# Query and key stacks of a relative self-attention: one-hot matmuls in place of a DRAM round, two heads in two row halves

## The diff under test

The parts no longer go to DRAM. A constant matrix `pick` of zeros and ones, loaded on ScalarE's queue, takes from 32 rows of the parts (four heads) the rows of two heads into their slots, on TensorE, by accumulating over the three parts; the result is copied from PSUM to q_st and k_st as bf16. q_st and k_st now hold head e*8+a: two heads (e = 0, 1) in rows 0 to 47 and 64 to 111, with the shift in the six rows behind each, and queries in natural order instead of even and odd. Every matmul on the stacks takes one half of the rows, and gives one head for 128 queries. The relative scores are taken for both halves of the queries at once and come as 16 groups of 16 matmuls (near) and 4 of 32 (border), instead of 20 of 8. GpSimd cuts the table of relative keys, which VectorE did. The projections of V and of the cross keys and values go through bank 7 beside the maxima, and the two score tiles of a unit share each of its two banks, with the near sum and exponential first.

```diff
@@ projections, stacks (TensorE)
+            def stack(n):
+                (what, at), (g0, w) = CUTS[n // 4], STEPS[n % 4]
+                part = (q_part, k_part)[what == "k"]
+                if n == 0:
+                    pe.wait_ge(ld_pick, 16)
+                pe.wait_ge(parts_done, n // 4 + 1)
+                pair_free("stack", n)
+                bank = bank_of("stack", n)
+                for m in range(3):
+                    for t in range(2):
+                        r = slice(32 * (g0 + t), 32 * (g0 + t) + 32)
+                        last = mm(ps[:, bank + t, :], pick[r, what == "k", m, w, :], part[r, at, m, :],
+                                  start=(m == 0), stop=(m == 2))
...
             def relative(n):
...
-                for e in range(8):
-                    k = 8 * part + e if part < 8 else EXTRA[f] + 8 * (part - 8) + e
-                    at = T_MID - 2 * k + (0 if part < 8 else (P, -P)[f])
-                    last = mm(ps[:, bank + e // 4, e % 4 * P:(e % 4 + 1) * P], table[:, at:at + P],
-                              q_st[:, f, :, :, k, :].rearrange("p e h b -> p (e h) b"), start=True, stop=True)
-                last.then_inc(rel_ready, 1)
+                if n < REL_NEAR:
+                    for x in range(8):
+                        i = 8 * n + x
+                        for e in range(E):
+                            r = half_rows(e, N_PROD)
+                            last = mm(ps[:, bank + e, :].rearrange("p (f x m) -> p f x m", f=2, x=8)[:, :, x, :],
+                                      table[r, T_MID - i:T_MID - i + P],
+                                      q_st[r, :, :, i, :].rearrange("p f a b -> p (f a) b"), start=True, stop=True)
...
+                else:
+                    f, part = (n - REL_NEAR) // 2, (n - REL_NEAR) % 2
+                    for x in range(16):
...
+                            last = mm(ps[:, bank + e, x * 32:(x + 1) * 32], table[r, at:at + P],
+                                      q_st[r, f, :, i, :], start=True, stop=True)
...
             def natural(u):
...
-                    for e in range(2):
-                        h = K4 * g + 2 * pair + e
-                        for ip in range(2):
-                            last = mm(ps[ip * BLK:(ip + 1) * BLK, n % 2, e * S:(e + 1) * S], q_st[:, f, ip, h, :, b],
-                                      k_st[:, b // 2, h, b % 2, :], start=True, stop=True)
+                    for t in range(2):
+                        a = 2 * g + t
+                        last = mm(ps[:, e, t * S:(t + 1) * S], q_st[r, f, a, :, b], k_st[r, b // 2, a, b % 2, :],
+                                  start=True, stop=True)
                     last.then_inc(nat_ready, 1)
...
-                for k in range(K4):
-                    for ip in range(2):
-                        last = mm(ps[ip * BLK:(ip + 1) * BLK, 2, k * 66:k * 66 + 66], q_st[:, f, ip, K4 * g + k, :, b],
-                                  table[:, T_MID - MAX_REL:T_MID - MAX_REL + 66], start=True, stop=True)
+                for t in range(2):
+                    last = mm(ps[:, 2, t * E * N_DIST:(t + 1) * E * N_DIST], q_st[0:BLK + N_PROD, f, 2 * g + t, :, b],
+                              dist[0:BLK + N_PROD].rearrange("p e r -> p (e r)"), start=True, stop=True)
...
             def scores(q):
...
-                for jh, at, done in ((1 - f, bank + 1, other_ready), (f, bank, near_ready)):
-                    for k in range(K4):
-                        h = K4 * g + k
-                        last = mm(ps[:, at, k * P:(k + 1) * P], k_st[:, b // 2, h, b % 2, jh * P:(jh + 1) * P],
-                                  queries(f, b, h), start=True, stop=True)
-                    last.then_inc(done, 1)
+                for c, jh in ((1, f), (0, 1 - f)):
+                    for t in range(2):
+                        a = 2 * g + t
+                        for e in range(E):
+                            r = half_rows(e, N_PROD + N_SHIFT)
+                            last = mm(ps[:, bank + e, (2 * t + c) * P:(2 * t + c + 1) * P],
+                                      k_st[r, b // 2, a, b % 2, jh * P:(jh + 1) * P], q_st[r, f, a, :, b],
+                                      start=True, stop=True)
+                            if c == 0 and t == 1:
+                                last.then_inc(score_ready, 1)
...
@@ ScalarE
+            act.dma_start(pick[:].rearrange("p q m w c -> p (q m w c)").bitcast(F32), picks).then_inc(ld_pick, 16)
...
+            def copy_stack(n):
+                act.wait_ge(stack_ready, 2 * (STACK_ORDER.index(n) + 1))
+                bank = bank_of("stack", n)
+                run(stack_target(n), ps[:, bank:bank + 2, :], ACT.Copy).then_inc(stacked_act, 1)
...
             def probabilities(q):
                 f, b, g = unit(q)
+                act.wait_ge(near_added, q + 1)
+                tile = near_tile(f, b, g)
+                run(tile, tile, ACT.Exp, scale=float(DK) ** -0.5).then_inc(exp_near, 1)
                 act.wait_ge(other_added, q + 1)
...
@@ VectorE
-            for f in range(2):
-                v.memset(q_st[:, f].rearrange("p e h b k -> p (e h b k)").bitcast(F32), 0.0).then_inc(zeros_set, 1)
...
@@ SyncE: the round through q_way and k_way is gone; the constant rows of the shift are placed in k_st
+            for half in range(2):
+                for n in range(4):
+                    stacked(sp, 4 * K_CUT[half] + n)
+                for e in range(E):
+                    sp.dma_start(k_st[BLK * e + N_PROD:BLK * e + N_PROD + N_SHIFT, half].rearrange(
+                                     "r a b j -> r (a b) j").bitcast(F32),
+                                 shift_rows.unsqueeze(1).to_broadcast([N_SHIFT, 2 * A, S // 2])).then_inc(ld_pattern, 16)
```

More of the change, by code:

```diff
@@ L60 @@
 SLIDE = 192 * DK
+N_DIST = 66
 PASSES = [(0, 0), (0, 1), (1, 0)]
[L63 to L66, removed]
+SECOND, THIRD = P, P + 1
+ROUND = P + 2
+FAR = P + 6
+SEL = P + 8
 CON = SEL + K4 * VC
@@ L74 @@
 AHEAD = 20
-REL_GROUPS = 10
-REL_FIRST = 2
-RV_AT = {17: (0, 0), 18: (0, 1)}
-PAIRS = [("rel", n) for n in range(2 * REL_GROUPS)]
+CUTS = [("q", 0), ("k", 0), ("k", 1), ("q", 1)]
+Q_CUT, K_CUT, CUT_BANK = (0, 3), (1, 2), (1, 0, 2, 7)
+STEPS = [(0, 0), (0, 1), (2, 0), (2, 1)]
+STACK_ORDER = [0, 1, 4, 5, 2, 3, 6, 7] + list(range(8, 16))
+STACKED_BY_DVE = (4, 5)
+REL_NEAR, REL_GROUPS = 16, 20
+RV_AT = {17: (0, 0), 18: (0, 1)}
+STARTUP = [("stack", _n) for _n in STACK_ORDER[:8]]
+WITH_MAXIMA = {0: [], 1: []}
+_later = [("stack", _n) for _n in STACK_ORDER[8:]] + [("rel", _n) for _n in range(REL_GROUPS)]
+for _u in range(2, AHEAD):
+    WITH_MAXIMA[_u] = [_later.pop(0) for _n in range(min(len(_later), 1 + _u % 2 + (_u > 16)))]
+assert not _later
+PAIRS = STARTUP + [item for _u in range(AHEAD) for item in WITH_MAXIMA[_u]]
 for _q in range(UNITS):
@@ L173, in build @@
         with ExitStack() as life:
-            k_st = sb("k_st", [P, 2, H, 2, S], BF16, stack=life)
+            q_st = sb("q_st", [P, 2, A, P, B], BF16, stack=life)
+            k_st = sb("k_st", [P, 2, A, 2, S], BF16, stack=life)
             V_RUN = 4 * B * H * VC
@@ L257, in build, with half_rows, scored, stack_target @@
         NORMS = [(0, 0), (1, 0), (0, 1), (1, 1), (2, 0), (2, 1)]
-        def queries(f, b, h):
-            return q_st[:, f, :, h, :, b]
+        def half_rows(e, n):
+            return slice(BLK * e, BLK * e + n)
         def near_tile(f, b, g):
-            return R[f][:].rearrange("p (h b) i -> p b h i", b=B)[:, b, K4 * g:K4 * g + K4, :]
+            return R[f][:].rearrange("p (e a b) i -> p b e a i", e=E, a=A)[:, b, :, 2 * g:2 * g + 2, :]
         def border_tile(f, b, g):
-            return Rx[f][:].rearrange("p (h b) e i -> p b h e i", b=B)[:, b, K4 * g:K4 * g + K4]
+            return Rx[f][:, b, :, 2 * g:2 * g + 2, :]
+        def scored(q):
+            bank = bank_of("unit", q)
+            return ps[:, bank:bank + 2, :].rearrange("p e (a c i) -> p e a c i", a=2, c=2)
+        def stack_target(n):
+            (what, at), (g, w) = CUTS[n // 4], STEPS[n % 4]
+            heads = slice(2 * g + w, 2 * g + w + 3, 2)
+            if what == "q":
+                return q_st[:, at, heads].rearrange("p a i b -> p a (i b)")
+            return k_st[:, at, heads].rearrange("p a b j -> p a (b j)")
         block = ctx.enter_context(nc.Block())
@@ L330, in place_shift @@
             def place_shift(f):
                 sp.wait_ge(negm_cut, B * (f + 1))
[L332 to L339, removed]
+                sp.dma_start(m_way[f].rearrange("m c t -> c m t"),
+                             mt[:].rearrange("c m i b -> c m (i b)")).then_inc(shift_out[f], 16)
@@ new lines, in far_scores, with project_values @@
+            def far_scores(f):
+                pe.wait_ge(q32_copied, f + 1)
+                if f == 0:
+                    pe.wait_ge(ld_blk, 16)
+                for b in range(B):
```

(91 more changed lines are left out.)

472 lines of the change are left out of this document (240 added, 232 removed).

## The program it belongs to

```python
B, S, H, dk = 4, 256, 16, 8                                   # D_MODEL = 128, MAX_REL = 32
Q, K, V = ((x @ W.T).reshape(B, S, H, dk) for W in (Wq, Wk, Wv))
rel_idx = jnp.clip(pos[None, :] - pos[:, None], -32, 32) + 32
rel_k, rel_v = rel_k_emb[rel_idx], rel_v_emb[rel_idx]         # [i, j, d]
scores = jnp.einsum('bihd,bjhd->bhij', Q, K) * inv_sqrt_dk
scores = scores + jnp.einsum('bihd,ijd->bhij', Q, rel_k) * inv_sqrt_dk
attn = softmax(scores)
ctx = jnp.einsum('bhij,bjhd->bihd', attn, V) + jnp.einsum('bhij,ijd->bihd', attn, rel_v)
x = layernorm(x + ctx.reshape(B, S, 128) @ Wo.T + b_o)
x = layernorm(x + cross_attention(x, ctx_1024, mask))         # one head, 256 x 256 scores for each b
h = silu(lin(x, w1)) * lin(x, w2)                             # 128 -> 512, all f32
x = layernorm(x + lin(gelu(lin(gelu(lin(h, h1)), h2)), w3))
```

## The kernel as it stood

| | |
|---|---|
| time, median of 3 | 280.05 us (279.05 to 280.34) |
| the profiled execution | 280.72 us, span 278.9 us |
| PE busy | 220.7 us, 79% |
| DVE busy | 182.3 us, 65% |
| ACT busy | 115.0 us, 41% |
| DMA moved | 16.54 MB |

### Its profile

How to read it: one execution, slowest core, us unless ns; L and a number is a source line. 1 busy time by engine, 2 the same in 40 slices (tenths; PEclk the granted TensorE clock), 3 DMA queues, 4 the chain that set the end, 5 groups by cost and what they waited for, 6 DMA issues and landing times.

```text
span 278.9 us, 5257 instructions
## 1 busy us (share of the span) xinstructions
PE 220.7 (79%) x2160; PEld 170.0 (61%) x2160; DVE 182.3 (65%) x395; ACT 115.0 (41%) x177; POOL 60.7 (22%) x108
## 2 busy tenths in 40 slices
PE   2964988886999989999278792284957999999992
PEld 1553766664887866667157561173735878888882
DVE  6991788887999965245945508927799763735304
ACT  1574455652545456465145521223344514451120
POOL 6033022221432231011201731302340020000202
PEclk9987699997999997999659898568699999999999
DMA  6799694000000000040000095000000000000101
GB/s 162 227 291 263 195 275 147 2 8 22 2 5 2 2 14 18 2 153 0 0 2 0 13 289 192 0 0 0 1 1 2 0 0 2 0 0 0 40 0 38
DMA packets 11719, 16.54 MB, mean 59 GB/s; under 512 B 1432, under 2 KB 8856, under 8 KB 11288
## 3 DMA queue, kind: packets, MB, share of 16 engines
q1 hardware_dynamic: 11696, 16.22, 19.4%
HBM read 12.34 MB, written 3.87 MB: 58 GB/s over the span
## 4 chain that ended last, share of the span: by engine, by line
PE 45%; DVE 34%; DMA 6%; issue 4%; SPq 4%; ACT 3%; POOL 2%; POOLq 0%; DVEq 0%
PE ps L626 16%; DVE mq L1067 10%; PE ps L478 5%; PE ps L527 4%; DVE catt L1109 4%; PE ps L497 3%; PE ps L611 3%; DVE R L1090 3%; DMA k_st<-k_way 3%; DVE mr L1070 3%; DVE q_st L1023 2%; PE ps L637 2%; PE ps L452 2%; PE ps L504 2%; PE ps L588 2%
## 5 line engine op out<-in xcount | busy, mean ns | idle before, releaser
L1067 DVE TENSOR_REDUCE mq<-ps 128x2 f32<-128x512 f32 x64 | 41.1, 684 | 11.3 <-PE ps L452 11.0
L626 PE MATMUL ps<-hid,w_upper 128*128 128x512 f32 x128 | 40.0, 393 | 1.8 <-DVE w_lower L1176 1.8
L478 PE MATMUL ps<-q_st,k_st 128*128 128x128 bf16 x256 | 34.8, 293 | 2.2 <-DMA q_st<-m_way 2.1
L478 PEld LDWEIGHTS ps<-q_st,k_st 128*128 128x128 bf16 x256 | 25.8, 113 | 9.2 <-issue 5.2
L778 ACT ACTIVATE poth<-ps 128x512 f32<-128x512 f32 x32 | 19.0, 593 | 27.5 <-DVE ps L1087 27.2
L626 PEld LDWEIGHTS ps<-hid,w_upper 128*128 128x128 f32 x128 | 23.6, 188 | 7.1 <-issue 2.2
L452 PE MATMUL ps<-k_st,q_st 128*64 128x256 bf16 x256 | 23.9, 305 | 3.6 <-DMA k_st<-k_way 3.3
L626 PE MATMUL ps<-hid,w_lower 128*128 128x512 f32 x64 | 24.9, 390 | 0.0
L1090 DVE TENSOR_TENSOR R<-ps,R 128x512 f32<-128x512 f32 x32 | 22.1, 690 | 3.4 <-PE ps L478 3.3
L1087 DVE TENSOR_TENSOR ps<-ps,Rx 128x128 f32<-128x128 f32 x32 | 9.5, 296 | 21.2 <-PE ps L478 21.2
L497 PE MATMUL ps<-R,vw 128*32 128x128 f32 x256 | 14.9, 308 | 9.5 <-DVE pvs L1095 9.1
(11 more groups left out here) (133 smaller groups left out, 406.4 us busy)
## 6 DMA issues: line engine op xcount, KB each, us to landing
k_st<-k_way SPq DMA_DIRECT2D x4, 512.0 KB, 5.5
w_whole<-in_h SPq DMA_DIRECT2D x2, 1024.0 KB, 9.7
q_st<-q_way SPq DMA_DIRECT2D x4, 256.0 KB, 5.1
k_st<-k_way SPq DMA_DIRECT2D x4, 256.0 KB, 6.8
q_way<-q_part SPq DMA_DIRECT2D x4, 192.0 KB, 4.4
k_way<-k_part SPq DMA_DIRECT2D x2, 384.0 KB, 3.8
slide<-in_relv SPq DMA_DIRECT2D x1, 768.0 KB, 9.4
xT_sb<-in_xT SPq DMA_DIRECT2D x2, 256.0 KB, 3.6
```

What stands on the lines that cost most here:

```text
L478: last = mm(ps[:, at, k * P:(k + 1) * P], k_st[:, b // 2, h, b % 2, jh * P:(jh + 1) * P], queries(f, b, h), start=True, stop=True)
L626: last = mm(ps[:, BANKS[f][o], :], w_part[m][:, c:c + P], hid[f][:, layer, a, k, :], start=(k == 0 and n == 0), stop=(k == NO - 1 and n == 2))
L1067: v.tensor_reduce(mq[:, at, h:h + 2], ps[:, n % 2, :].rearrange("p (h j) -> p h j", h=2), AX.X, ALU.max).then_inc(nat_read, 1)
```

## Forecast, written ahead of the run

It took ScalarE to bound the stretch ahead of the first sum, VectorE the overlap of maxima and sums, TensorE the second half. Sum: 280 - 7.5 (startup) - 3 (second half) + 0.5 (collisions), 270 us, range 263 to 281.

## On the chip

The kernel now needs 10.0% more time.

The kernel after took 309.61 us, median of 4 (307.69 to 314.15), against 280.19: a ratio of 1.0998, interval 1.0927 to 1.1069. The ratio leaves out the run of 314.15 us, which is over 1.5% above the fastest. The change made the kernel about 30 us slower. The forecast was 270 us, 263 to 281.

A forecast was written before the change was run, and what follows sets the result against it.

The forecast's parts named there:

- The shorter startup: Start of the kernel: without the DRAM round and memset, first scores at 19 us instead of 28, 9 us earlier.
- the stretch ahead of the first sum: First maxima to first sum: ScalarE's 37 us against 31 us of maxima ends it; 7 to 8 of 9 us kept.
- the six copies on ScalarE: Copies moved from the startup to ScalarE ahead of the first sum, counted within its 37 us there.
- nothing is gained from 68 to 100 us: Where maxima and sums run together: VectorE is busy 94 to 99%, so no time is saved.
- 2.53 us of VectorE a unit: VectorE's need per unit from 68 to 100 us: 1.20 + 0.34 + 0.69 + 0.30 us.
- The 3 us gained in the second half: Second half, led by TensorE: overlapping row halves halve the 1.02 us of scores; 3 us saved over 16 units.
- The later release of the pair of banks: Second half: the pair of banks is released about 1 us later, after both exponentials, offsetting part of the scores' gain.
- what is behind doesn't change: Cross attention and network, behind the second half, were to stay as they were, with no gain or loss.
- The rival for a slower kernel, at 284 us: Row halves and 32-row picks don't overlap: TensorE takes near 20 us more, ahead phase ends later; slower 0.16.

## Afterwards

### Why the prediction was wrong

The prediction was 270 us, range 263 to 281; the kernel went from 280.2 to 309.6 us.

- **The shorter startup was right.** It put the first scores at 19 us; they came at 19.03, and the first maxima at 19.4 instead of 28.8 us. The picks (the one-hot matmuls that replace the DRAM round) are quick: at full clock six of them of 512 columns took 0.82 us with pairs of row groups overlapping, and 1.29 us in a variant in which all 128 rows were used and nothing could overlap.
- **The step that failed is the one for the stretch ahead of the first sum: ScalarE ends it with 37 us of work, so 7 to 8 of the 9 us gained are kept.** That stretch, from the first maxima to the first sum, was put at about 42 us (its first sum near 61 us; before the change the first sum came at 68.0, not at the 70 that was taken). It took 62.6, where it had been 39.2: 23.4 us lost against 9.4 gained. ScalarE's work was right, 36.6 us busy in that stretch. But the step weighed ScalarE against VectorE alone and left out TensorE, which was busy 54.7 of the 62.6 us, at a clock of 0.56. From 45 to 63 us the chain is TensorE's alone: natural scores, relative scores, a projection, the next natural scores; behind it come ScalarE's copies and GpSimd's bias. Three parts of the 23.4 us were told apart:
  - *Work that had cost nothing.* The startup that the change cut had not been idle. In the kernel before, while the stacks went through DRAM, TensorE projected V (L388) and the cross keys (L394) and values (L409); in these lines of its timeline the second number is the length:

```profile
11.48 1.95 PE L388 MATMUL ps<-w_sb,xT_sb 128*128 128x128 f32 x16
13.27 1.88 PE L394 MATMUL ps<-ctx_sb,xw_sb 128*128 128x512 f32 x4
19.15 3.62 PE L409 MATMUL ps<-xw_sb,ctx_sb 128*128 128x128 f32 x16
```

  Now they stand between the maxima, five pieces of 2.00 us in the chain. With them and their copies left out, the stretch fell from 62.6 to 51.4 us, 11.2 less at half clock; left out of the variant with all 128 rows and half the columns, they gave 7.7. The prediction counted the six copies on ScalarE and nothing for the matmuls.
  - *The clock.* With all 128 rows and half the columns (so that TensorE streams about as long as with overlapping halves) the clock in the stretch was 0.77 instead of 0.56, and the stretch took 55.8 instead of 62.6 us; with the projections away in both, 48.1 instead of 51.4. So 3.3 to 6.8 us. This is rough: these variants also hold the shift back by a wait of about 3 us, without which the clock's share would come out larger, and stream slightly fewer columns, which makes it smaller.
  - *The rest, 8.9 us,* is left in the variant with half the columns and no projections (48.1 against 39.2). About 3 of it are that variant's own wait, and its clock was 0.74 against 0.94. Eight later picks with copies of 1.03 us, the copies of relative scores and a part of the cutting on VectorE stand there in the chain too; no run separated them.
- **The clock was not in the prediction at all.** It had overlap as a pure gain. The granted clock fell to 0.50 (1.2 GHz) at 20 us, after TensorE had gone over to picks on 32 rows and scores on 48 (and one pair of matmuls a unit on 112), and while it was busy 37.35 of 40 us. With the same matmuls on all 128 rows it read 0.96 from 20 to 60 us and 0.92 from 60 to 120; with as many columns one after another on few rows it stayed at 0.50 up to 180 us, at 361.9 us in all. The kernel before also used half tiles, but halves of the array's columns, with all rows, and its clock from 40 to 60 us was 1.00. TensorE was busy 19.26 of the 20 us from 20 to 40, so idle gaps were not the reason there. The Trainium skill, page "TensorE: Matmul & The Clock Gate", Part 1, says that a gate passes half the pulses or all by how busy TensorE has been lately. The two levels agree with these traces, but a busy TensorE did not keep its clock here, and the measurement decides. Rows alone do not explain every stretch either: the variant with all rows read 0.76 from 120 to 180 us, and the one with all rows and half the columns 0.60 from 60 to 120.
- **That nothing is gained from 68 to 100 us became a loss of 3.0 us.** The prediction's 2.53 us of VectorE a unit held only where TensorE kept up. With all rows and clock 0.97 the stretch took 31.3 us, against 33.7 in the kernel after and 30.7 before, so 2.4 of the 3.0 came back with the clock, although TensorE had more to stream.
- **The 3 us gained in the second half became 7.5 lost.** The scores did overlap, as supposed: 0.60 us for eight, even at half clock, where they had taken 1.02. But the values' matmuls, untouched, took 1.08 us on the chain where they could take 0.57 before, and the three groups of relative values, the same columns in both kernels, 4.83 + 3.65 + 9.45 = 17.9 us on the chain against 1.73 + 3.45 + 5.36 = 10.5 (the third stands behind the last sum; the chain before holds 149 of these 160 matmuls). The three variants with half the columns on all rows, at clocks of 0.71 to 0.75, took 60.9, 64.4 and 65.0 us for the stretch instead of 65.6, so what the clock costs there is known only as 0.6 to 4.7 us. The later release of the pair of banks, on which 1 us was put, is in these numbers too and was not tried by itself.
- **That what is behind doesn't change was off by 6.2 us.** All of it lies between the start of the last sum and the end of the last group of relative values, 10.6 us before and 17.2 after. That group after the change (the chain of waits again):

```profile
189.13 9.45 PE ps L575 x80
```

  and before it:

```profile
162.03 5.36 PE ps L527 x72
```

  The clock in this piece was 1.00 before and 0.63 after. Two variants had 1.00 there too and took 12.8 us: the one with all rows, and the one without the projections, whose rows are those of the kernel after. The variant with all rows and half the columns had 0.68 and took 16.2. So the low clock costs 4.4 us there, but the rows in use did not decide it; what did stays open, and so do the 2.2 us by which 12.8 is above the 10.6 of before at the same clock.
- **The rival for a slower kernel, at 284 us, had the wrong mechanism.** It said that the halves do not overlap. They do (0.82 against 1.29 us above). The Trainium skill, page "TensorE: Matmul & The Clock Gate", Part 3, says that small matmuls placed in separate row groups run at the same time in the array, and the trace agrees. The loss comes from the clock and from where the moved work now stands.

The measured outcome has two main causes. The first is work that the DRAM round had hidden, the projections of V and of the cross keys and values, which now stand between the maxima: 11.2 us by leaving them out of the kernel after, 7.7 by leaving them out of the variant with half the columns. The second is the low clock of TensorE, 3.3 to 6.8 us ahead of the first sum and 2.4, 0.6 to 4.7 and 4.4 us in the three stretches behind it, together 11 to 18 of the 40 us lost. That few rows bring the clock down is shown for 20 to 120 us; behind that the clock was low for reasons that are in part open. Some 9 us ahead of the first sum and 5 to 9 behind it are not separated. These are differences of single profiled executions, and the kernel after itself ran between 307.7 and 314.2 us. No variant came below 296 us: what the kernel would take with its clock at full speed throughout was not measured.

### What to carry to other kernels

Before cutting a wait, list what other engines do during it: here TensorE's projections were free inside the DRAM round and cost 8 to 11 us outside it. When the work of a stretch is added up, add it up for every engine that the change touches: here ScalarE's sum was right and TensorE's was missing. When several small matmuls are packed side by side in the rows, read the granted clock by stretches before and after: here a TensorE that was busy 37.35 of 40 us on such matmuls ran at half clock, and matmuls that nobody touched slowed down with it. And look at what a variant adds besides what it is meant to change: here a wait of about 3 us went into the price of the clock.

### What the runs showed of the hardware

- With the same columns one after another, the granted clock from 20 to 60 us was 0.50 on matmuls of 32 to 54 rows (TensorE busy 40.00 of 40 us) and 0.96 on 128 rows. On 128 rows with half the columns it was 0.87, and from 60 to 120 us 0.60 with TensorE busy 47.49 of 60 us, where all the columns gave 0.92 with 48.88.
- Filler matmuls on all rows (128 x 256 columns, two ahead of each bank of natural scores) left the clock at 0.50 from 20 to 60 us. From 60 to 80 us, where the projections stood beside them, it read 0.98; in the kernel after it read 0.50 beside the same projections. The filler cost more than it gave back: 345.40 us, and 345.47 with other numbers in it. That these two agree to 0.1 us says that it made no difference here whether the filler's numbers were nearly all zeros or not.
- Rows that hold zeros counted: 64 rows in each half instead of 48 or 54 went with a clock of 0.66 instead of 0.50 between 20 and 60 us (a pair of matmuls a unit also took 128 rows instead of 112), with no change in the whole time.
- The price of the clock on the same instructions: from the last sum to the end of the last group of relative values 12.8 us at 1.00 and 17.2 us at 0.63.
